# Mixing done cell by cell inside the attention, peak scores masked on TensorE

### Which function is being tuned?

```
xn = layernorm(x);  q, k = split(xn @ W_attn)
y  = softmax(causal(q k^T / 4)) v
e  = v[1:] - y[:-1]                         # next value minus attention output
qa = -leaky_relu(-q[1:] / 4, slope 0.02);   ka = sigmoid(0.02 * (xn[:-1] @ W_k2) / 4)
y2 = tril(qa ka^T) e, shifted down by one row   # linear attention, no softmax
out = x + (y + y2) @ W_proj + ffn(xn)
```

### Which lines change?

The third stage and the early tiles are gone. All mixing steps are new entries in the one list of steps that orders the attention. One to three blocks into each cell, the cell before is turned (`tokens`), divided, subtracted (`error`) and folded into a state for its four heads (`state`, which computes the states after all four tiles at once). In the 8 own cells the masked inner products (`inner`, copied by ScalarE, masked by GpSimd) come in the second half of the cell itself, and the mixed sum (`apply`) in the cell after. The projection (`project`) is per tile and takes a bank too: chunk 2 in the course of cell 12, chunk 3 at the very end. These steps share the three PSUM banks with the peaks in the order of the list. The sums stay in SBUF, and qa, ka and the parts are loaded during the attention. The diagonal mask of the peaks is now added by one more 128-column matmul in the same bank, and VectorE takes plain maxima, of two heads in one instruction where a bank holds two of the same tile. ScalarE's exponential takes its scale from a register instead of a column. Left out below: tiles, semaphores and loads.

```diff
+    def mix_after(g, j):
+
+        found = []
+        c, n = cells[g]
+        if g:
+            p = g - 1
+            own = cells[p][0] >= OWN_CHUNK
+            if j == 1:
+                found.append(("tokens", p, 0))
+            if j == 2:
+                found.append(("error", p, 0))
+            if j == 3:
+                found.append(("state", p, 0))
+            if own and j in (5, 6):
+                found.append(("apply", p, j - 5))
+        if c >= OWN_CHUNK:
+            if 7 <= j < 7 + TPC:
+                found.append(("inner", g, j - 7))
+            if 8 <= j < 8 + TPC:
+                found.append(("keep", g, j - 8))
+        if c > OWN_CHUNK and n == 0 and j >= TPC * CPB - 5 and j < TPC * CPB - 1:
+            found.append(("project", c - 1, j - (TPC * CPB - 5)))
+        return found
...
             if x < 2:
                 steps.append(("scores", b, x))
+                if x == 1 and g and j == 0:
+                    steps.append(("sums", g - 1, 0))
             elif b:
                 steps.append(("product", b - 1, 0))
             share = (len(todo) - before + 2 - x) // (3 - x)
             steps += [("peak", w, 0) for w in todo[before:before + share]]
             before += share
-        tile = j - FIRST_EARLY
-        if g == NG - 1 and 0 <= tile <= NE:
-            if tile < NE:
-                steps.append(("early_turn", tile, 0))
...
+    steps += [("product", len(blocks) - 1, 0), ("sums", NG - 1, 0), ("tokens", NG - 1, 0), ("error", NG - 1, 0),
+              ("state", NG - 1, 0)]
+    for u in range(TPC // OTILES):
+        steps.append(("apply", NG - 1, u))
+        steps += [("project", CPB - 1, t) for t in range(OTILES * u, OTILES * (u + 1))]
+    ring = [step for step in steps if step[0] in ("peak", "tokens", "state", "inner", "apply", "project")]
+    place = {step: r for r, step in enumerate(ring)}
+    copied = [step[0] in ("inner", "apply") for step in ring]
...
                 def peak(w):
                     _, g, unit = peaks[w]
                     c, n = cells[g]
                     if w == first_unit[g] and n == 0:
                         pe.wait_ge(q_loaded[c], 16 * LOADS)
                         pe.wait_ge(k_loaded[c], 16 * LOADS)
-                    pe.wait_ge(peak_read, START + w - SLOTS + 1)
+                    bank = take(("peak", w, 0))
                     for i, h, seg, at in unit:
                         wd = width(g, i, seg)
-                        last = nc.tensor.matmul(slot[w % SLOTS][:, at:at + wd],
+                        last = nc.tensor.matmul(bank[:, at:at + wd],
                                                 qst[c % BUFS][rows_of(h), column(n, h), P * i:P * (i + 1)],
-                                                kst[seg][rows_of(h), column(n, h), 0:wd], start=True, stop=True)
-                    last.then_inc(peak_scored, 1)
+                                                kst[seg][rows_of(h), column(n, h), 0:wd],
+                                                start=True, stop=(seg < c))
+                        if seg == c:
+                            at += P * i
+                            last = nc.tensor.matmul(bank[:, at:at + P], first.mask_kq[:, :], first.pick[:, :],
+                                                    start=False, stop=True)
+                    last.then_inc(slot_filled, 1)
...
+                def tokens(g):
+                    bank = take(("tokens", g, 0))
+                    if g == 0:
+                        pe.wait_ge(heads.consts, heads.MADE + 1)
+                    pe.wait_ge(acc_copied, START + g + 1)
+                    for t in range(TPC):
+                        last = nc.tensor.transpose(bank[:, P * t:P * (t + 1)], yt[g % 2][:, P * t:P * (t + 1)],
+                                                   heads.ident[:, :])
+                    last.then_inc(slot_filled, 1)
...
+                def state(g):
+                    c, n = cells[g]
+                    tiles = state_tiles(g)
+                    R, W = len(tiles), QH * D
+                    rows, k = group_rows(n), n // 2
+                    bank = take(("state", g, 0))
+                    out = bank[rows, 0:R * W]
+                    pe.wait_ge(e_done, START + g + 1)
+                    pe.wait_ge(rows_loaded[c], 32)
+                    if c:
+                        pe.wait_ge(slot_read, read_at(("state", g - NQ, 0)))
+                        before = carry[(c - 1) % 2][rows, k, TPC - 1, :].rearrange("p (h w) -> p h w", w=PAD)[:, :, 0:D]
+                        nc.tensor.matmul(out.rearrange("p (r h d) -> p r h d", r=R, d=D),
+                                         heads.ident[rows, rows],
+                                         before.unsqueeze(1).to_broadcast([P // 2, R, QH, D]), start=True, stop=False)
+                    for t in range(TPC if c < CPB - 1 else TPC - 1):
+                        after = [r for r, tile in enumerate(tiles) if tile >= t]
+                        some = out[:, after[0] * W:].rearrange("p (r h d) -> p r h d", r=len(after), d=D)
+                        added = e[g % 2][:, t, :, 0:D].unsqueeze(1).to_broadcast([P, len(after), QH, D])
+                        last = nc.tensor.matmul(some, ka[c % 2][:, t, P // 2 * n:P // 2 * (n + 1)], added,
+                                                start=(c == 0 and t == 0), stop=(t == tiles[-1]))
+                    last.then_inc(slot_filled, 1)
...
+                def inner(g, t):
+                    bank = take(("inner", g, t))
+                    pe.wait_ge(parts_loaded[g], PARTS)
+                    span = slice(P * t, P * (t + 1))
+                    for h in range(QH):
+                        last = nc.tensor.matmul(bank[:, P * h:P * (h + 1)], kpart[g % 2][0:SR, h, span],
+                                                qpart[g % 2][0:SR, h, span], start=True, stop=True)
+                    last.then_inc(slot_filled, 1)
...
+                def apply(g, u):
+                    c, n = cells[g]
+                    f = c - OWN_CHUNK
+                    rows, k = group_rows(n), n // 2
+                    bank = take(("apply", g, u))
+                    pe.wait_ge(slot_read, read_at(("state", g, 0)))
+                    pe.wait_ge(own_loaded[f], 16)
+                    for x in range(OTILES):
+                        t = OTILES * u + x
+                        source = carry[c % 2][rows, k, t - 1, :] if t else carry[(c - 1) % 2][rows, k, TPC - 1, :]
+                        pe.wait_ge(am_kept, START + keep_count[g, t])
+                        out = bank[:, P * x:P * (x + 1)]
+                        nc.tensor.matmul(out, source, qa[f][rows, k, P * t:P * (t + 1)], start=True, stop=False)
+                        for h in range(QH):
+                            last = nc.tensor.matmul(out[PAD * h:PAD * (h + 1), :], e[g % 2][:, t, h, :],
+                                                    am[t][:, h, :], start=False, stop=True)
+                    last.then_inc(slot_filled, 1)
...
+                def project(c, t):
+                    bank = take(("project", c, t))
+                    if t == 0 and c == OWN_CHUNK:
+                        pe.wait_ge(w_loaded, 16 * (1 + QH))
+                    if t % OTILES == 0:
+                        pe.wait_ge(slot_copied, copied_at(("apply", NQ * (c + 1) - 1, t // OTILES)))
                     for k in range(CB):
+                        nc.tensor.matmul(bank[:, 0:C], first.xnt[c % 2][:, k, P * t + 2:P * (t + 1) + 2],
+                                         w_proj[:, k, :], start=(k == 0), stop=False)
+                    for n in range(NQ):
+                        last = nc.tensor.matmul(bank[:, 0:C], yy[:, n, P * t:P * (t + 1)], w_pad[:, n, :],
+                                                start=False, stop=(n == NQ - 1))
+                    last.then_inc(slot_filled, 1)
+
+                for kind, which, part in steps:
...
+                def error(g):
+                    c, n = cells[g]
+                    pool.wait_ge(rows_loaded[c], 32)
+                    pool.wait_ge(slot_read, read_at(("tokens", g, 0)))
+                    if g >= 2:
+                        before = cells[g - 2][0] >= OWN_CHUNK
+                        pool.wait_ge(slot_filled, filled_at(("apply", g - 2, TPC // OTILES - 1) if before
+                                                            else ("state", g - 2, 0)))
+                    nc.gpsimd.tensor_tensor(e[g % 2][:, :, :, 0:D],
+                                            y[:, :, :].rearrange("p (t h) d -> p t h d", h=QH),
+                                            vnext[c % 2][:, :, P // 2 * n:P // 2 * (n + 1)].rearrange(
+                                                "p t (h d) -> p t h d", d=D), ALU.subtract).then_inc(e_done, 1)
...
+                def keep(g, t):
+                    pool.wait_ge(slot_copied, copied_at(("inner", g, t)))
```

(139 more changed lines are left out.)

683 lines of the change are left out of this document (178 added, 505 removed).

### What did one profiled run look like?

The page is one execution under the profiler, slowest core; times in us unless marked ns, Lnnn a source line. Parts: engine busy times, 40 slices in busy tenths (PEclk is TensorE's granted clock), DMA queues, the critical chain, the costliest instruction groups (busy, mean ns, idle before and its releaser), DMA issues. The chain is left out here.

```text
span 618.2 us, 10417 instructions; the slowest of 8 cores (606.3 to 618.2 us)
## 1 busy us (share of the span) xinstructions
PE 538.7 (87%) x3740; PEld 202.8 (33%) x3740; DVE 466.0 (75%) x1197; ACT 364.9 (59%) x426; POOL 59.7 (10%) x92
## 2 busy tenths in 40 slices
PE   0999968999999999999999999999999867857567
PEld 0657641222222222222222222222222223246555
DVE  3783849558999999999999999989999334145344
ACT  1465535445667766877776777868779754701011
POOL 6410112000101000101000000000000011011011
PEclk9999985557999999999999999999999997967779
DMA  8269960810034000016000000031000393099971
GB/s 242 98 187 181 304 200 15 95 28 18 35 50 73 18 19 2 17 31 91 2 19 2 17 2 18 2 90 66 1 19 1 70 206 100 18 131 180 180 146 47
DMA packets 52101, 46.69 MB, mean 76 GB/s; under 512 B 4881, under 2 KB 50194, under 8 KB 52050
## 3 DMA queue, kind: packets, MB, share of 16 engines
q1 hardware_dynamic: 49010, 40.26, 32.7%
q0 software_dynamic: 1200, 3.93, 1.7%
q10 hardware_dynamic: 1840, 1.84, 1.1%
HBM read 27.00 MB, written 18.88 MB: 74 GB/s over the span
## 5 line engine op out<-in xcount | busy, mean ns | idle before, releaser
L1332 ACT ACTIVATE prob<-score,expscale 128x1024 f32<-128x1024 f32 (+3 forms) x320 | 300.9, 985 | 128.0 <-PE score L1213 78.3
L1357 DVE TENSOR_REDUCE pmax<-slot 128x1 f32<-128x512 f32 x384 | 242.9, 684 | 13.8 <-PE slot L1180 12.1
L1180 PE MATMUL slot<-kst,qst 64*128 64x512 f16 (+3 forms) x640 | 191.3, 371 | 19.6 <-DVE pmax L1352 6.2
L1208 PE MATMUL score<-qst,kst 64*128 64x512 f16 (+3 forms) x640 | 157.5, 362 | 2.4 <-ACT prob L1332 1.8
L1227 PE MATMUL acc<-prob,val 128*32 128x512 f32 (+3 forms) x1280 | 156.3, 561 | 0.2 <-ACT yt L1316 0.2
L1352 DVE CUSTOM_DVE_ANT_0 sums<-slot,mask_qk 128x256 bf16<-128x256 f32 (+3 forms) x256 | 111.9, 486 | 19.0 <-PE slot L1180 17.3
L1180 PEld LDWEIGHTS slot<-kst,qst 64*128 64x128 f16 x640 | 47.4, 95 | 200.3 <-DVE pmax L1357 114.1
L1208 PEld LDWEIGHTS score<-qst,kst 64*128 64x128 f16 x640 | 36.3, 95 | 28.1 <-ACT prob L1332 13.9
L1303 POOL DMA_DIRECT2D y_scratch<-yt x15 | 8.3, 555 | 379.1 <-ACT yt L1316 379.1
L1633 ACT ACTIVATE y2t<-obank 128x512 f32<-128x512 f32 x8 | 4.8, 597 | 63.9 <-PE obank L1542 63.9
L1213 PE MATMUL score<-mask_kq,pick 128*128 128x128 f16 x256 | 38.8, 237 | 0.0
(11 more groups left out here) (151 smaller groups left out, 393.0 us busy)
## 6 DMA issues: line engine op xcount, KB each, us to landing
y_scratch<-yt POOLq DMA_DIRECT2D x15, 256.0 KB, 2.7
kst<-k_scratch SPq DMA_DIRECT2D x24, 128.0 KB, 4.9
qst<-q_scratch SPq DMA_DIRECT2D x24, 128.0 KB, 6.4
m_kst<-ka_part_scratch SPq DMA_DIRECT2D x24, 128.0 KB, 9.3
m_qst<-qa_part_scratch SPq DMA_DIRECT2D x24, 128.0 KB, 9.8
x_all<-x_in SPq DMA_DIRECT2D x4, 512.0 KB, 9.0
xn_scratch<-xn SPq DMA_DIRECT2D x4, 512.0 KB, 6.3
q_scratch<-part SPq DMA_DIRECT2D x8, 256.0 KB, 4.0
```

The costliest lines, as they stand in the source:

```text
L1180: last = nc.tensor.matmul(slot[w % SLOTS][:, at:at + wd], qst[c % BUFS][rows_of(h), column(n, h), P * i:P * (i + 1)], kst[seg][rows_of(h), ...
L1208: last = nc.tensor.matmul(score[half][:, e, 0:wd], keys, qst[c % BUFS][rows_of(h), column(n, h), t0:CH], start=True, stop=not diag)
L1332: nc.scalar.activation(prob[(2 * b + half) % (2 * PROBS)][:, :, 0:wd], score[half][:, :, 0:wd], ACT.Exp, scale=first.expscale[:, :]).then_ ...
L1357: last = nc.vector.tensor_reduce(dst, src, AX.X, ALU.max)
```

### What were the times without the change?

| | |
|---|---|
| median of 3 runs | 618.83 us (617.21 to 619.77) |
| the profiled execution's own time | 619.88 us |
| its span on the slowest core | 618.2 us (all cores 606.3 to 618.2) |
| busy, share of the span | TensorE 87%, VectorE 75%, ScalarE 59%, GpSimd 10% |
| chain that ended last, longest share | SyncE's queue issuing the loads of L855, 5% (539.7 to 587 us) |
| moved by DMA | 46.69 MB |

### What happened to the run time?

Change in run time: +7.7%.

The changed kernel took 664.72 us (median of 4 runs, 663.92 to 671.3) against 618.03 us: ratio 1.0775 (95% interval 1.0701 to 1.0848). It is 46.7 us slower, where about 69 us less had been forecast. Times and ratios are of runs in which no die was slowed at a lower clock, which leaves out 646.75 us of the kernel with masks on 64 rows and, of the seven runs of the kernel before beside the experiments, 623.72 and 621.18 us.

The account below looks back on a forecast made before the run. VectorE's maxima were taken to bound the peaks, with TensorE as busy, then a tail of last cell and third stage. Sum: 618.8 - 79 - 12 + 11 + 3 + 8 = 550 us, 8 times in 10 within 534 to 574.

Parts of the forecast that it names:

- TensorE's additions: Among the peaks: 256 masks, turning, states, inner products and applies, about 65 us of work; 16 us taken, including bank waits.
- VectorE's 8 us net gain: Among the peaks: loses 21 us of accumulator reads and about 5 us by joined maxima, gains about 18 us of work.
- The rival for this: Theory B for masks on 64 rows: adding into columns just written waits, whatever the rows; 655 us or more, 0.16 us each.
- The third stage's 79.2 us: Behind the last cell: the third stage took the remaining 79 us to 618.2, and the change removes them.
- 12 less 3 forecast: In the last cell: about 12 us of waiting for early tiles' loads removed, 3 us added by six copies on ScalarE.
- the 11 estimated: At the end: the last cell's own mixing, from copy and turning to four projections and a store, adds 11 us.
- The way named for a slower end: Among the peaks: roughly 110 mixing steps each stop TensorE's stream 0.8 us, about 90 us; end near 630 us.

### Why was the prediction wrong?

The kernel got 46.7 us slower (664.7 against 618.0), mainly because the mask moved to TensorE: with the whole change but the mask back on VectorE it took 624.8 us, 40 us less. With the mask alone moved, in the kernel as it was, it took 667.6 us, 8.3% longer (interval 7.2 to 9.3%). The mixing in the cells, which was to bring the gain, comes out at 1.2% slower (interval 0.15 to 2.2%), about 7 us: it pays among the peaks for all that it saves behind them.

**The step that failed: TensorE's additions were given 16 us.** The prediction counted 65 us of new TensorE work for masks and mixing, noted that the busy shares (94.8 of 100 us on TensorE, 94.6 on VectorE) leave little room, and then charged 16 us for it, net 8 us after VectorE's relief. The stretch up to the last maxima grew by 108 us, from 483.9 to 592.0. With the mask back on VectorE it ended at 554.6 us, so about 71 us of the growth belong to the mixing and 37 to the masks (about 5 of the 71 are clock, an estimate: TensorE was at half clock for 68.3 us in place of 58.0). On the cores at full clock the last eight of the sixteen cells took 272.1 us before, 327.1 with the mixing alone and 347.1 with the whole change: 55 us for the mixing and 20 us for 128 of the 256 masks. So the 65 us were too small a count as well as charged at a quarter. After the change TensorE stood at 98.55 of 100 us and VectorE at 84.90, idle 101.5 us in all ahead of its maxima: what was put on the one lengthened the stretch, and what was taken off the other mostly became waiting.

**What a mask costs was mis-sized.** The prediction had no term of its own for the 256 masks; read by their 128 columns they look short. In the trace a peak matmul on 64 rows starts 0.16 us after a mask on 128 rows, where it starts 0.056 us after a mask on 64 rows, and the 128-row mask itself starts 0.10 us later behind its peak than a 64-row one does. With as many masks on 64 rows (half of each mask left out) the kernel took 624.0 us; with none 617.0. So 41 of the 48 us that the masks cost come from their 128 rows: each passage between 64-row and 128-row work holds TensorE about 0.10 us, and a mask put between two peaks makes two. In the last eight cells the masks on 128 rows took 19.7 us more than those on 64 rows, with 206 passages more, 0.10 us each. The Trainium skill states the rule in TensorEngine Tiling (Array Packing), section Key Properties: a change of the tiling mode, not only of the tile, drains the engine. The trace agrees, with about 0.10 us for each change, also where the rows stay at 128 and only the columns of the weights change (0.159 us from a mask to a product, against 0.066 between two masks of the scores in one form). The rival for this, that a matmul adding into columns just written must wait for them, falls: the 64-row masks add into the same columns, start 0.109 us after a 256-column peak and let the next peak start after 0.056 us.

**VectorE's 8 us net gain did not come.** It counted on 26 us less of accumulator reads and of joined maxima, against 18 us of new work. The reads (21.3 us) went, but with masks on TensorE that only turned into waiting. What the relief is worth without those masks: 617.0 us with plain maxima and no masks on either engine, 624.8 us with VectorE's mask, 7.8 us.

**The mixing: the saving was right, its price was not.** The third stage's 79.2 us went, and the last cell fell from 48.7 to 38.4 us (12 less 3 forecast, 10.3 measured). But what lies behind the last cell took 25.7 us, not the 11 estimated: two projections end 2.6 us apart even at full clock, and the stretch began with the clock falling. VectorE's additions behind the last two projections, then the changed kernel's stretches behind the last cell (length, then PE, PEld, DVE, ACT, POOL, granted clock):

```profile
656.88 0.43 DVE L1574 TENSOR_TENSOR outt<-slot,mres 128x256 f32<-128x256 f32 x1 [4.54 <-PE slot L1356]
659.47 0.42 DVE L1574 TENSOR_TENSOR outt<-slot,mres 128x256 f32<-128x256 f32 x1 [2.17 <-PE slot L1356]
```

```profile
634.00:640.00 6.00, 3.47 (x35) 1.71 (x32) 0.68 (x2) 1.32 (x4) 0.72 (x1) 0.81 0.01 1
640.00:645.00 5.00, 3.90 (x27) 2.35 (x25) 0.36 (x1) 0.39 (x1) 0.00 (x0) 0.50 0.00 0
645.00:650.00 5.00, 5.00 (x17) 4.17 (x18) 0.42 (x1) 0.00 (x0) 0.00 (x0) 0.70 0.02 3
650.00:655.00 5.00, 4.40 (x34) 3.13 (x33) 0.43 (x1) 0.39 (x1) 0.00 (x0) 1.00 0.15 52
```

TensorE was busy 3.47 of 6 us between the dependent steps, and the next 5 us ran at 0.50, the lower of its two levels (1.2 GHz). And with VectorE keeping the mask, the mixing brought the last maxima 70.7 us later (554.6 against 483.9 us); the 65 us that it gains behind them (68.9 us in place of 134.3) are eaten there. Of the 55 us that it adds to the last eight cells, about 16 are passages between forms (158 more, an estimate at 0.10 us each).

**The way named for a slower end is not the main one.** It gave 630 us if each mixing step held up TensorE's order by waiting for another engine, about 90 us in all. With all steps and waits kept but one matmul in each step, the kernel took 626.0 us, 38.7 less, so much of the price is in the matmuls. It is not all: in the last eight cells, where the mixing costs 58 us on top of the masks (347.1 against 289.1), this gave back 26 us. The other 32 us, of the turning, the one matmul left in each step, the passages, the waits and the shared banks, were not separated, and waits may be part of them.

### What carries over to other kernels?

Where two engines are both near 95% in a steady stretch, charge work moved onto either at its full price and count little for work taken off the other: here a count of 65 us met 108, and 26 us off VectorE were worth 8. Price a short matmul by the form of its neighbours, not by its columns: in a stream on 64 rows, a 128-row matmul cost 0.15 us more than a 64-row one on the mean of 128 masks, and 0.2 us where it stood between two 64-row ones. Read that from the starts of the records, since their durations overlap and showed 0.23 us against 0.22.

### What did the runs show of the hardware that was not expected?

The exponential, which takes its scale from a register instead of a 128x1 column, became shorter (mean ns after the bar's first number; before, then after):

```profile
L1332 ACT ACTIVATE prob<-score,expscale 128x1024 f32<-128x1024 f32 x224 | 237.3, 1112 | 67.6 <-PE score L1208 48.2 <-PE score L1213 18.7
...
L1332 ACT ACTIVATE prob<-score,expscale 128x256 f32<-128x256 f32 x32 | 14.9, 473 | 19.3 <-PE score L1213 18.6
```

```profile
L1447 ACT ACTIVATE prob<-score 128x1024 f32<-128x1024 f32 x224 | 220.3, 1029 | 103.2 <-PE score L1257 67.4 <-PE score L1262 34.5
...
L1447 ACT ACTIVATE prob<-score 128x256 f32<-128x256 f32 x32 | 12.2, 384 | 26.6 <-PE score L1262 25.6
```

That is 83 ns less at 1024 columns and 89 at 256, whatever the size. The Trainium skill (ScalarE: Activation LUTs, section What ACT_TABLE_LOAD costs) says that a per-partition pointer operand adds about 93 ns to an activation; the trace comes near it. The other runs fall in line: 1027 to 1030 ns at 1024 columns in all with the register, 1113 ns in the kernel with the masks alone, which keeps the column. The register was not tried alone. In the last cell, 26 full-width exponentials at 83 ns are about 2 us, an estimate, of the 10.3 us by which that cell became shorter.
